# Feed-forward loop: the rounding of x moved behind the first weighting, the row scale ahead of a maximum, and the down projection cut in two halves

## What was changed

On GpSimd the order of a step becomes: reciprocal root for the hidden row of t-1, weighting of chunk 0, rounding of x for tile t+1, reciprocal root for tile t+2, weighting of chunks 1 to 3. Before, the weighting of chunk 0 came first and the rounding, for tile t+2, last. On VectorE the sum of squares (`h_sum`) comes ahead of the last maximum of t-1, and the row scale (`h_scale`) ahead of the maximum of chunk 0. On TensorE the down product is two halves of 8 matmuls, behind chunks 1 and 2, and each half waits for its own half of hT. `sg` and `hf` get four buffers where they had two, the up product four PSUM banks and the down product two.

```diff
--- before.py
+++ after.py
@@ -1055,8 +1055,8 @@
         xc = sb("xc", [P, 2, D], F32)
         xq = sb("xq", [P, 2, D], BF16)
         xT = sb("xT", [P, 2, KD, P], BF16)
-        sg = sb("sg", [P, 2, CH], F32)
-        hf = sb("hf", [P, 2, CH], F32)
+        sg = sb("sg", [P, NC, CH], F32)
+        hf = sb("hf", [P, NC, CH], F32)
 
         z = sh.r["k"][:, 0, :].bitcast(F32).rearrange("p (b n) -> p b n", b=2)
         junk = sb("junk", [P, 2, CH], BF16)
@@ -1070,7 +1070,7 @@
         xst = sb("xst", [P, 2, 16], F32)
         hst = sb("hst", [P, 2, 24], F32)
         ps = [ctx.enter_context(nc.psum_tensor(f"fps{i}", [P, 512], F32)) for i in range(8)]
-        Gp, Up, Yp = ps[0:2], ps[2:4], ps[6]
+        Gp, Up, Yp = ps[0:2], ps[2:6], ps[6:8]
 
         ydq_done = sem("ydq_done")
         lnw_in, gate_in, gate_tanh = sem("lnw_in"), sem("gate2_in"), sem("gate2_tanh")
@@ -1080,7 +1080,8 @@
         xT_in = [sem(f"xT_in{slot}") for slot in range(2)]
         g_done, u_done, silu_done, h_done, sq_done, z_done = (sem(n) for n in ("g_done", "u_done", "silu_done", "h_done", "sq_done", "z_done"))
         hs_done = {n: sem(f"h_{n}") for n in ("max", "sum", "veps", "rstd", "allmax", "clip", "inv", "scale", "dq", "round", "int")}
-        hT_in, y_done, y_out, stored = (sem(n) for n in ("hT_in", "fy_done", "fy_out", "stored"))
+        y_done, y_out, stored = (sem(n) for n in ("fy_done", "fy_out", "stored"))
+        hT_in = [sem(f"hT_in{half}") for half in range(2)]
         block = ctx.enter_context(nc.Block())
 
         x1_tiles = x1.rearrange("(t p) d -> t p d", p=P)
@@ -1139,7 +1140,7 @@
                 wait(sp, y_done, t)
                 for half in range(2):
                     wait(sp, hs_done["int"], 2 * t + half + 1)
-                    sp.dma_start_transpose(hT[:, half * 8:half * 8 + 8, :], hq[:, i, half * I // 2:(half + 1) * I // 2]).then_inc(hT_in, 16)
+                    sp.dma_start_transpose(hT[:, half * 8:half * 8 + 8, :], hq[:, i, half * I // 2:(half + 1) * I // 2]).then_inc(hT_in[half], 16)
 
             turn_x(0, 0)
             for t in range(TILES + 2):
@@ -1184,26 +1185,26 @@
                 wait(pool, h_done, n + 1)
                 if c == 0:
                     wait(pool, hs_done["int"], 2 * (t - 1))
-                nc.gpsimd.tensor_tensor(z[:, i, c * CH:(c + 1) * CH], hf[:, c % 2, :], lnw[:, c * CH:(c + 1) * CH], ALU.mult).then_inc(z_done, 1)
+                nc.gpsimd.tensor_tensor(z[:, i, c * CH:(c + 1) * CH], hf[:, c, :], lnw[:, c * CH:(c + 1) * CH], ALU.mult).then_inc(z_done, 1)
 
             def step(t, i, has=(1, 1, 1, 1, 1)):
                 x2, x1_, now, last, _ = has
-                if now:
-                    weighted(t, i, 0)
                 if last:
                     hidden_rstd(t - 1, 1 - i)
+                if now:
+                    weighted(t, i, 0)
+                if x1_:
+                    round_x(t + 1, 1 - i)
                 if x2:
                     quant_x(t + 2, i)
                 if now:
                     weighted(t, i, 1)
                     weighted(t, i, 2)
                     weighted(t, i, 3)
-                if x2:
-                    round_x(t + 2, i)
-
-            for t in range(2):
-                quant_x(t, t)
-                round_x(t, t)
+
+            quant_x(0, 0)
+            round_x(0, 0)
+            quant_x(1, 1)
             pool.wait_ge(lnw_in, 16)
             run(pool, step)
 
@@ -1224,22 +1225,22 @@
                 if c == 0:
                     wait(act, hs_done["sum"], t - 1)
                 wait(act, sq_done, n - 1)
-                nc.scalar.activation(junk[:, c % 2, :], hf[:, c % 2, :], ACT.Square, accum_out=hst[:, i, 4 + c:5 + c]).then_inc(sq_done, 1)
+                nc.scalar.activation(junk[:, c % 2, :], hf[:, c, :], ACT.Square, accum_out=hst[:, i, 4 + c:5 + c]).then_inc(sq_done, 1)
 
             def hidden_int(t, i):
                 wait(act, hs_done["round"], t + 1)
-                wait(act, hT_in, 32 * (t - 1))
                 for half in range(2):
+                    wait(act, hT_in[half], 16 * (t - 1))
                     cols = slice(half * I // 2, (half + 1) * I // 2)
                     nc.scalar.activation(hq[:, i, cols], z[:, i, cols], ACT.Copy, bias=-MAGIC).then_inc(hs_done["int"], 1)
 
             def silu(t, i, c):
                 n = NC * t + c
                 wait(act, g_done, n + 1)
-                wait(act, h_done, n - 1)
+                wait(act, h_done, n - NC + 1)
                 if c == 0:
                     wait(act, xs_done["dq"], 2 * t + 2)
-                nc.scalar.activation(sg[:, c % 2, :], Gp[c % 2][:, :], ACT.Silu, scale=xdq[:, i, 0:1]).then_inc(silu_done, 1)
+                nc.scalar.activation(sg[:, c, :], Gp[c % 2][:, :], ACT.Silu, scale=xdq[:, i, 0:1]).then_inc(silu_done, 1)
 
             def step(t, i, has=(1, 1, 1, 1, 1)):
                 _, x1_, now, last, last2 = has
@@ -1314,9 +1315,9 @@
                 n = NC * t + c
                 wait(dve, silu_done, n + 1)
                 wait(dve, u_done, n + 1)
-                wait(dve, z_done, n - 1)
-                wait(dve, sq_done, n - 1)
-                nc.vector.scalar_tensor_tensor(hf[:, c % 2, :], Up[c % 2][:, :], xdq[:, i, 1:2], sg[:, c % 2, :],
+                wait(dve, z_done, n - NC + 1)
+                wait(dve, sq_done, n - NC + 1)
+                nc.vector.scalar_tensor_tensor(hf[:, c, :], Up[c][:, :], xdq[:, i, 1:2], sg[:, c, :],
                                                ALU.mult, ALU.mult).then_inc(h_done, 1)
 
             def z_max(t, i, c):
@@ -1353,24 +1354,25 @@
             def result(t, i):
                 slot = x1t[:, bass.ds(t % XS, 1), :].rearrange("p a d -> p (a d)")
                 wait(dve, y_done, t + 1)
-                nc.vector.scalar_tensor_tensor(slot, Yp[:, :], hst[:, i, 15:16], slot, ALU.mult, ALU.add).then_inc(y_out, 1)
+                nc.vector.scalar_tensor_tensor(slot, Yp[i][:, :], hst[:, i, 15:16], slot, ALU.mult, ALU.add).then_inc(y_out, 1)
 
             def step(t, i, has=(1, 1, 1, 1, 1)):
                 x2, x1_, now, last, last2 = has
                 if now:
                     hidden(t, i, 0)
                 if last:
+                    h_sum(t - 1, 1 - i)
                     z_max(t - 1, 1 - i, NC - 1)
-                    h_sum(t - 1, 1 - i)
                 if x2:
                     x_stats(t + 2, i)
                 if last:
                     h_max(t - 1, 1 - i)
                 if now:
                     hidden(t, i, 1)
-                    z_max(t, i, 0)
                 if last:
                     h_scale(t - 1, 1 - i)
+                if now:
+                    z_max(t, i, 0)
                 if x1_:
                     x_dequant(t + 1, 1 - i)
                 if x2:
@@ -1408,18 +1410,20 @@
                 n = NC * t + c
                 if c == 0:
                     wait(pe, xT_in[i], x_landed(t, i))
-                for w, bank, gone, done in ((wgT, Gp, silu_done, g_done), (wuT, Up, h_done, u_done)):
-                    wait(pe, gone, n - 1)
+                for w, bank, gone, count, done in ((wgT, Gp[c % 2], silu_done, n - 1, g_done), (wuT, Up[c], h_done, n - NC + 1, u_done)):
+                    wait(pe, gone, count)
                     for k in range(KD):
-                        last = nc.tensor.matmul(bank[c % 2][:, :], xT[:, i, k, :], w[:, k, c * CH:(c + 1) * CH], start=(k == 0), stop=(k == KD - 1))
+                        last = nc.tensor.matmul(bank[:, :], xT[:, i, k, :], w[:, k, c * CH:(c + 1) * CH], start=(k == 0), stop=(k == KD - 1))
                     last.then_inc(done, 1)
 
-            def down(t):
-                wait(pe, y_out, t)
-                wait(pe, hT_in, 32 * (t + 1))
-                for k in range(KI):
-                    last = nc.tensor.matmul(Yp[:, :], hT[:, k, :], wdT[:, k, :], start=(k == 0), stop=(k == KI - 1))
-                last.then_inc(y_done, 1)
+            def down(t, i, half):
+                if half == 0:
+                    wait(pe, y_out, t - 1)
+                wait(pe, hT_in[half], 16 * (t + 1))
+                for k in range(half * KI // 2, (half + 1) * KI // 2):
+                    last = nc.tensor.matmul(Yp[i][:, :], hT[:, k, :], wdT[:, k, :], start=(k == 0), stop=(k == KI - 1))
+                if half:
+                    last.then_inc(y_done, 1)
 
             for j in range(3):
                 pe.wait_ge(sh.wT_in[j], 64)
@@ -1428,11 +1432,13 @@
                 _, x1_, now, last, last2 = has
                 if now:
                     gate_up(t, i, 0)
-                if now:
                     gate_up(t, i, 1)
+                if last2:
+                    down(t - 2, i, 0)
+                if now:
                     gate_up(t, i, 2)
                 if last2:
-                    down(t - 2)
+                    down(t - 2, i, 1)
                 if now:
                     gate_up(t, i, 3)
```

(14 more changed lines are left out.)

## The computation

```python
def activation_quant(x):
    s = 127 / jnp.clip(jnp.max(jnp.abs(x), axis=-1, keepdims=True), 1e-5, None)
    return jnp.clip(jnp.round(x * s), -128, 127) / s
def weight_quant(w):
    s = 1.0 / jnp.clip(jnp.mean(jnp.abs(w)), 1e-5, None)
    return jnp.clip(jnp.round(w * s), -1.0, 1.0) / s
def bit_linear(x, w):
    return activation_quant(x) @ weight_quant(w).T
def rms_norm(x, weight):
    return weight * (x * jax.lax.rsqrt(jnp.mean(x * x, axis=-1, keepdims=True) + 1e-6))
def ffn(x):
    h = silu(bit_linear(x, w_gate)) * bit_linear(x, w_up)
    return bit_linear(rms_norm(h, ln_weight), w_down)
x = x + tanh(g_ffn) * ffn(layernorm(x))
```

## Where the time went without the edit

| what | value |
|---|---|
| time, median of 3 runs | 2172.78 us (2170.72 to 2173.34) |
| the profiled execution, its own time | 2171.31 us |
| its span | 2169.5 us |
| PE busy over the span | 2049.5 us (94%) |
| DVE busy | 1535.7 us (71%) |
| ACT busy | 990.3 us (46%) |
| POOL busy | 343.6 us (16%) |
| gate and up matmuls (L1414), x1024 recorded | 241.3 us |
| weighting on POOL (L1187), x128 | 161.4 us, 1271 ns each |

### Its profile

How to read it: one execution, slowest core, us unless ns; L and a number is a source line. 1 busy time by engine, 2 the same in 40 slices (tenths; PEclk the granted TensorE clock), 3 DMA queues, 4 the chain that set the end, 5 groups by cost and what they waited for, 6 DMA issues and landing times. The chain is left out here.

```text
span 2169.5 us, 38828 instructions
## 1 busy us (share of the span) xinstructions
PE 2049.5 (94%) x13834; PEld 1350.3 (62%) x13834; DVE 1535.7 (71%) x3909; ACT 990.3 (46%) x2280; POOL 343.6 (16%) x382
## 2 busy tenths in 40 slices
PE   3599999999999999999999999999999969999997
PEld 1367777777777777777777777777777733333332
DVE  6776767676666676777777777777676648888884
ACT  6343334444433433443343344334333327777775
POOL 0100000000000000000000000000000017777773
PEclk9799999999999999999999999999999989999998
DMA  9343434434343434345454545554342443444443
GB/s 329 98 97 60 98 83 97 90 90 90 90 98 81 104 81 102 91 109 108 110 111 114 112 110 112 108 115 101 78 107 55 109 120 81 102 96 107 104 100 75
DMA packets 522965, 223.53 MB, mean 103 GB/s; under 512 B 469937, under 2 KB 474033, under 8 KB 522673
## 3 DMA queue, kind: packets, MB, share of 16 engines
q1 hardware_dynamic: 522800, 221.36, 44.1%
HBM read 87.03 MB, written 23.07 MB: 51 GB/s over the span
## 5 line engine op out<-in xcount | busy, mean ns | idle before, releaser
L550 ACT ACTIVATE QK<-ps 128x512 f16<-128x512 f32 x256 | 152.8, 597 | 983.5 <-PE ps L915 983.5
L926 PE MATMUL ps<-w_v,xcT 128*128 128x512 f16 x1536 | 380.3, 386 | 14.7 <-DVE VO L673 9.2
L915 PE MATMUL ps<-xcT,w_q 128*128 128x256 f16 x3072 | 379.7, 274 | 8.5 <-DVE w_q L719 8.5
L915 PE MATMUL ps<-xcT,w_k 128*128 128x256 f16 x3072 | 380.2, 274 | 0.0
L961 PE MATMUL ps<-w_o,OT 128*128 128x512 f16 x1536 | 374.5, 380 | 0.0
L915 PEld LDWEIGHTS ps<-xcT,w_q 128*128 128x128 f16 x3072 | 301.7, 98 | 98.5 <-issue 9.0
L915 PEld LDWEIGHTS ps<-xcT,w_k 128*128 128x128 f16 x3072 | 302.2, 98 | 36.4
L811 DVE SCALAR_TENSOR_TENSOR QK<-ps,QK 128x512 f16<-128x512 f32 x256 | 176.8, 691 | 197.7 <-ACT QK L550 197.7
L558 ACT ACTIVATE Pf<-ps,nb_,bscl 128x256 f32<-128x256 f32 x512 | 283.1, 561 | 38.7 <-DVE nb_ L791 37.8
L1414 PE MATMUL fps<-w_v,xT 128*128 128x512 bf16 x1024 | 241.3, 383 | 24.8 <-DMA xT<-xq 18.4
L961 PEld LDWEIGHTS ps<-w_o,OT 128*128 128x128 f16 x1536 | 150.7, 98 | 179.6 <-issue 1.9
(11 more groups left out here) (113 smaller groups left out, 1885.5 us busy)
## 6 DMA issues: line engine op xcount, KB each, us to landing
craw<-in_ctx_dram SPq DMA_DIRECT2D x16, 512.0 KB, 3.8
xraw<-in_x_dram SPq DMA_DIRECT2D x16, 512.0 KB, 4.5
VO<-in_L_xattn_Wo_dram SPq DMA_DIRECT2D x8, 1024.0 KB, 6.7
resid<-in_x_dram SPq DMA_DIRECT2D x16, 512.0 KB, 4.2
PT<-Ps SPq DMA_TRANSPOSE x512, 2.5
x<-resid SPq DMA_DIRECT2D x16, 512.0 KB, 3.0
VO<-in_L_ffn_w_gate_dram SPq DMA_DIRECT2D x32, 256.0 KB, 2.9
VO<-in_L_ffn_w_up_dram SPq DMA_DIRECT2D x32, 256.0 KB, 2.9
```

The costliest lines, as they stand in the source:

```text
L915: done = nc.tensor.matmul(QKp[i % 2][:, side * S:(side + 1) * S], w[:, pw, kt, i * P:(i + 1) * P], xcT[:, par, side, pm, kt, :], start=(kt ...
L926: done = nc.tensor.matmul(bank[:, :], xcT[:, par, 1, pm, kt, t * P:(t + 1) * P], w_view["v"][:, pw, kt, group * 512:(group + 1) * 512], st ...
```

## Forecast, written ahead of the run

A ring of engines other than TensorE was taken to set the 11.50 us period; new rings at 10.95 us save 0.55 us on about 29 tiles, 16 us, plus 1 to 2 us at the end: 2155 us, range 2145 to 2166.

## On the chip

New time over old: 0.9963, so close to no change.

| what | before | after |
|---|---|---|
| time, median | 2173.05 us (5 runs, 2170.72 to 2174.18) | 2164.72 us (5 runs, 2163.0 to 2167.41) |
| ratio after / before | | 0.9963, 95% interval 0.9949 to 0.9978 |
| span of the profiled execution | 2169.5 us | 2165.6 us |
| period of the tile loop, mean of 29 (first to thirtieth down product) | 11.487 us | 11.281 us |
| feed-forward part, first matmul to end of the profiled execution | 389.6 us | 382.4 us |

The kernel is 8.3 us faster (0.37%), less than half of the 18 us forecast. (One slow execution, of 6763 us, among the ten of a later kernel is left out of its median and ratio.) The two profiled spans differ by only 3.9 us, because the attention stage, whose code is the same, ended later in the profiled execution of after: the first feed-forward matmul starts at 1783.18 where it started at 1779.91, 3.3 us later.

What follows compares the result with a forecast made beforehand.

Steps and rivals of the forecast that it cites:

- The bound: TensorE in the feed-forward stage: 48 matmuls need 10.4 us a tile, so it could save 1.1 us at most.
- The old ring: Rounding of x, weighting and maximum of chunk 0, row scale, ScalarE (idle 2.77 us): sets period; then about 10.4 us.
- The new ring: Through hT: first down half, gate product and silu, hidden rounding, landing and wake-up, 10.8 us a tile.
- the step from the sum of 10.8 to 10.95: Tile period: the new rings interlock, so 10.95 us was taken instead of 10.8 or 10.7 us.
- other new ring: Through GpSimd and VectorE, with rounding of x ahead of the weighting of chunk 1: about 10.7 us a tile.
- The size: Tile loop of the feed-forward stage: 0.55 us saved on about 29 tiles, 16 us.
- The allowance of 1 to 2 us for the end: Last tile: its down halves give some 1 to 2 us, as the first starts before the second has landed.
- The rival on the side of slower: Turned x makes every tile's first matmul wait: period about 11.7 us, time 2179 us; slower by over 0.2%, chance 0.07.

## Afterwards

### Why the prediction was half right

**Measured.** The change took the kernel from 2173.05 to 2164.72 us, a ratio of 0.9963 (0.9949 to 0.9978). The forecast was 2155 us, range 2145 to 2166: the direction was right and the time lies in the range, near its slow end, but the gain is 8 us where 18 were forecast, less than half.

**Main cause of the outcome.** Two things happened. The moved rounding of x opened a ring (a chain of waits that closes on itself one tile later) between GpSimd and VectorE that had set the tile period at 11.5 us, and a second ring took over at 11.22 us, so only 0.2 to 0.3 us a tile was gained. The second goes through the down product: first down half, chunk 2, second down half, gate product of chunk 3, silu 3, first integer half of the hidden row, its transpose, first down half of the next tile. In the changed kernel's trace that is 5.19 us from the first half to the gate product of chunk 3 (24 matmuls), 1.07 to silu 3, 0.58 to the integer pass, 1.12 to the issue of the transpose and 3.26 until the next half starts: 11.22 us, the whole period. A run in which the first half also had to wait for the second half of hT, 1.3 us later, lengthened a full-clock tile from 11.2 to 12.5 or 12.6 us, so nothing on that ring has slack.

**The bound: held.** The prediction said that TensorE needs 10.4 us a tile and could save 1.1 us at most. No kernel had a mean period under 10.87 us.

**The old ring: wrong path, at no cost.** The prediction named a chain through the rounding of x, the weighting and the maximum of chunk 0 to the row scale and ScalarE, and put it down as what set the period. With the down product whole behind chunk 2 and only the rounding of x left at its old place, at the end of the GpSimd step, the maximum and the weighting were out of the chain to the scale and the period was still 11.43 us (2169.62 us); with the rounding moved as well it was 10.87 us (2157.24 us). The ring runs from the weighting of chunk 3 over the rounding of x and the weighting of chunk 0 to VectorE's maxima and back to hidden chunk 3. In the kernel before it can be followed from one weighting of chunk 3 (2043.89) to the next (2055.40), 11.51 us:

```profile
2043.89 1.27 POOL L1187 TENSOR_TENSOR w_k<-hf,lnw 128x512 f32<-128x512 f32 x1 [1.60 <-DVE hf L1319]
...
2045.14 0.69 POOL L1172 TENSOR_SCALAR xc<-xc,xst 128x512 f32<-128x512 f32 x1
...
2047.48 1.27 POOL L1187 TENSOR_TENSOR w_k<-hf,lnw 128x512 f32<-128x512 f32 x1
...
2050.45 0.19 POOL L1165 TENSOR_TENSOR xst<-xst,cst 128x1 f32<-128x1 f32 x1 [1.18 <-DVE xst L1285]
...
2051.30 2.52 POOL L1187 TENSOR_TENSOR w_k<-hf,lnw 128x512 f32<-128x512 f32 x2
...
2052.61 0.69 DVE L1324 TENSOR_REDUCE hst<-w_k 128x1 f32<-128x512 f32 x1 [0.44 <-POOL w_k L1187]
...
2054.57 0.75 DVE L1319 SCALAR_TENSOR_TENSOR hf<-fps,xdq,sg 128x512 f32<-128x512 f32 x1
...
2055.40 1.27 POOL L1187 TENSOR_TENSOR w_k<-hf,lnw 128x512 f32<-128x512 f32 x1 [1.59 <-DVE hf L1319]
```

By this reading ScalarE's 2.77 us of waiting for the scale only followed from the ring. The change moves the rounding as well as the rest, so the wrong path cost the forecast nothing, which was luck: the reason given for the gain was not the one that gave it. Whether the old ring then needs the 10.4 us that the prediction gave it no run shows, only that it lets 10.87 through. These two runs had the down product in one piece; in the changed kernel itself the rounding was not put back alone.

**The new ring: the step that failed.** The prediction summed the ring through the transpose of the hidden row (hT) as first down half 1.73 us, gate product of chunk 2 and silu 1.6, rounding to first integer half 4.2, landing 3.2, wake-up 0.1: 10.8 us. Measured: half to rounding pass 3.39 (against 3.33), rounding pass to issue of the transpose 4.57 (against 4.2), issue to the next half 3.26 (against 3.3). The missing 0.4 us lies nearly all in the middle term. It was taken from the kernel before, where rounding pass to integer pass is 3.18 us, plus 1.0 for the first integer half, which measured 1.12 to the issue. In the changed kernel the 3.18 is 3.45, since silu 3 stands between the two and has to wait for its gate product (0.17 us of recorded idle time, and it no longer starts under the end of the square before it), which the second down half keeps back. The prediction counted the first half as a delay on this ring and forgot that the second half stands ahead of chunk 3. With the gate product of chunk 3 put ahead of the second half, and nothing else changed, that term went back to 3.17 us, the period to 10.94 us in a steady tile and 10.99 in the mean, and the kernel took 2152.78 us (0.9913, 0.9895 to 0.9932): close to the 10.95 us and 2155 us of the forecast. The closeness is in part luck, as the step from the sum of 10.8 to 10.95, for rings that interlock, was not worked out from any row. The prediction's other new ring, about 10.7 us through GpSimd and VectorE, set the period of no kernel here; none ran fast enough to test it.

**The size.** 0.55 us on 29 tiles was forecast, 0.206 measured (11.487 to 11.281): 16 us against 6.0. That is the gap between the 18 us forecast and the 8 measured. The loop's steady tiles gain 0.27 us (11.50 to about 11.23); the mean is smaller because the first tiles of the changed kernel run at up to 11.8 us, where those of before took 10.9 to 11.6. The allowance of 1 to 2 us for the end was a little high: behind the thirtieth down product the changed kernel needs 29.35 us against 30.04, 0.7 us less.

**What each part is worth.** The down halves and the extra buffers with the old orders gave nothing that can be measured (2169.84 us, 0.9993, 0.9983 to 1.0002; period 11.47 us). The new orders and buffers with the down product left in one piece behind chunk 2 gave 0.9937 (0.9920 to 0.9953) and a period of 10.87 us, more than the whole change. So the halves, placed behind chunks 1 and 2, cost part of what the orders won: 11.281 less 10.87 is 0.41 us a tile.

**The rival on the side of slower: not seen, but near.** The prediction gave the turned x about 0.4 us to spare. In the changed kernel the last pass of the rounding of x (first line) ends at 2050.58, its transpose (second line) is issued at 2050.64 and takes 2.4 us, and the matmuls that need it come at about 2053.14 (2051.41 and eight of 0.216): some 0.1 us to spare.

```profile
2048.92 1.66 POOL L1177 TENSOR_SCALAR xq<-xc 128x512 bf16<-128x512 f32 x1 [0.18 <-issue]
...
2050.64 1.20 SPq L1137 DMA_TRANSPOSE xT<-xq  x1
```

At the shorter period of the kernel with the down product whole, TensorE does wait for it in every tile, 0.3 us in the mean.

### What to carry to other kernels

In a software pipeline over several engines, write the period as a sum along each ring and include everything that stands ahead in each engine's order, not only the data dependencies: half a product moved ahead of a chunk delays that chunk's whole chain, and a term measured in the old order has to be added up again in the new one. An idle engine with a long wait is not proof that the ring goes through it; look for the ring whose links have no gap. When work is cut in pieces, put first what feeds the longest latency: four gate matmuls ahead of a down half were worth 11 us here (by the two ratios to the kernel before).

### What was not expected of the hardware

In the kernel whose first down half waited for both halves of hT, TensorE idled 2.0 us once a tile, and behind 17 of 29 such waits its granted clock fell: these tiles took 14.2 us instead of 12.5, with a granted clock of 0.88 over such a tile and 0.60 over the 4.28 us behind the wait (the levels are 1.2 and 2.4 GHz). In the changed kernel, with waits of mostly 0.6 us, it stayed at 1.00 over 270 us of the loop.

The transpose's row on the issuing queue is no measure of its latency: two issues take 2.61 us there, while each takes 3.2 us from issue to landing. The Trainium skill, Perfetto Trace Analysis, section "Per-instruction lifecycle: what the profiler-reported window actually captures", says that for a DMA the whole data movement lies outside the recorded window. The trace agrees, with the next down half starting 3.26 us behind the first issue.
